# Layer 2's probabilities turned by 32x32 blocks and a trip through DRAM, in a redesigned four-layer graph attention kernel

## The edit

The change has two parts.

The first is a redesign of steps in all layers. In layers 0 and 3 VectorE now does one add with a minimum for each graph, and the leaky function moves to ScalarE as a Prelu activation; the maxima come from tiny operations on [128 x 2]. In layer 1 the scores and minima come from one operation, and the row term is added to the mask on GpSimd. The layer norm's multiply by gamma, its add of beta and the residual sum of layer 2 move to GpSimd. Gamma, beta and two biases are loaded as broadcast rows instead of being spread by TensorE, and the setup products and all five step lists are new.

The second concerns layer 2's probabilities of pairs 0 to 6. VectorE turns the 32x32 blocks of each quad in place, SyncE's queue stores each quad (256 KB) to a DRAM tensor, and when all four quads are stored, four transfers of 256 KB load them back with the blocks in turned places. TensorE's transposes and ScalarE's copies are gone for those pairs. Pair 7 is turned as before.

```diff
+BLOCK = 32
+BLOCKS = P // BLOCK
+TURNED2 = tuple(range(0, 7))
...
+        kept_probs2 = nc.dram_tensor("kept_probs2", [BLOCKS, BLOCK, BLOCKS, QUADS, C * G * BLOCK], F32).ap()
...
+        def in_blocks(buf, pair, j, c, g):
+
+            return at(buf, pair)[:, j].rearrange("p c g n -> p (c g n)").rearrange("p (b k i) -> p k b i", b=BLOCKS, i=BLOCK)[:, c * G + g]
+
+        def te2_block(pair, j, c, g):
+
+            if pair in TURNED2:
+                return in_blocks(te2, pair, j, c, g)
+            return at(te2, pair)[:, j, c, g, :].rearrange("p (b i) -> p b i", i=BLOCK)
+
+        def ptm2_block(pair, j, c, g):
+
+            if pair in TURNED2:
+                return at(ptm2, pair).rearrange("p j c g n -> p (j c g n)")\
+                    .rearrange("p (a k i) -> p k a i", a=BLOCKS, i=BLOCK)[:, (j * C + c) * G + g]
+            return at(ptm2, pair)[:, j, c, g, :]
...
+            def keep_quad2(j):
+                def emit(pair):
+                    sp.wait_ge(s["probs_turned2"], turns2[f"tp2_{j}", pair])
+                    if turned_count(pair) > 1:
+                        sp.wait_ge(s["swapped2"], 16 * BLOCKS * (turned_count(pair) - 1))
+                    sp.dma_start(kept_probs2[:, :, :, j].rearrange("a i b x -> (a i) b x"),
+                                 at(te2, pair)[:, j].rearrange("p c g n -> p (c g n)").rearrange("p (b x) -> p b x", b=BLOCKS))\
+                      .then_inc(kept2[j], 16)
+                return emit
+
+            def load_swapped2(pair):
+                for kept in kept2:
+                    sp.wait_ge(kept, 16 * turned_count(pair))
+                read_out(sp, made["pv2"], pair, "ptm2")
+                for b in range(BLOCKS):
+                    rows_of = at(ptm2, pair)[b * BLOCK:(b + 1) * BLOCK].rearrange("p j c g n -> p (j c g n)")
+                    sp.dma_start(rows_of.rearrange("p (a x) -> p a x", a=BLOCKS),
+                                 kept_probs2[:, :, b].rearrange("a i j x -> i a (j x)")).then_inc(s["swapped2"], 16)
+
...
+            def load_rows(pair):
+                sp.dma_start(flat(rows[:, GAMMA:]), ins["later_rows"].broadcast_to([P, len(LATER_ROWS) * D])).then_inc(s["rows_loaded"], 16)
...
-                for j in range(QUADS):
-                    ready(pe, drained[f"pt2_{j}"], pair)
+                if pair in TURNED2:
+                    pe.wait_ge(s["swapped2"], 16 * BLOCKS * turned_count(pair))
+                else:
+                    for j in range(QUADS):
+                        probs_turned_by_pe(pe, drained[f"pt2_{j}"], pair)
                 take_bank(pe, "pv2", pair)
                 bank = bank_of("pv2", pair)
                 for c in range(C):
                     for g in range(G):
                         for j in range(QUADS):
                             last = pe.matmul(bank[j * HD:(j + 1) * HD, (c * G + g) * P:(c * G + g + 1) * P],
-                                             at(v2, pair)[:, g, (c * QUADS + j) * HD:(c * QUADS + j + 1) * HD], at(ptm2, pair)[:, j, c, g, :],
+                                             at(v2, pair)[:, g, (c * QUADS + j) * HD:(c * QUADS + j + 1) * HD], ptm2_block(pair, j, c, g),
                                              start=True, stop=True)
...
+            def leaky_logits(n):
+
+                def emit(pair):
+                    ready(act, drained[f"kb{n}"], pair)
+                    ready(act, s[f"qk{n}"], pair)
+                    read_out(act, s[f"exp{n}"], pair, "lk")
+                    for g in range(G):
+                        last = act.activation(at(lk[n], pair)[:, g, :], at(lk[n], pair)[:, g, :], ACT.Prelu, scale=-1.0,
+                                              bias=at(qk[n], pair)[:, g, 0:1], alpha=SLOPE)
...
+            def masked_columns(n, least_done):
 
                 def emit(pair):
                     ready(dve, made[f"kb{n}"], pair)
+                    ready(dve, s["neg0"], pair)
+                    read_out(dve, s[f"leaky{n}"], pair, "lk")
+                    read_out(dve, least_done, pair, "small")
+                    dve.nop(nofuse=True)
+                    for g in range(G):
+                        last = dve.tensor_tensor_reduce(
+                            at(lk[n], pair)[:, g, :], bank_of(f"kb{n}", pair)[:, g * P:(g + 1) * P], at(neg0, pair)[:, g, :],
+                            -1.0, HUGE, ALU.add, ALU.min, at(ntop[n], pair)[:, g:g + 1])
+                    last.then_inc(drained[f"kb{n}"], 1)
...
-                    read_out(dve, exp_done, pair, "lk")
-                    for g in range(G):
-                        last = dve.scalar_tensor_tensor(out=at(lk[n], pair)[:, g, :],
-                                                        in0=bank_of(f"kb{n}", pair)[:, g * P:(g + 1) * P],
-                                                        scalar=at(qk[n], pair)[:, g, 0:1], in1=at(neg0, pair)[:, g, :],
-                                                        op0=ALU.add, op1=ALU.add)
-                    last.then_inc(drained[f"kb{n}"], 1)
-                return emit
-
-            def leaky_logits(n, leaky_done, max_done, exp_done):
-
-                def emit(pair):
-                    ready(dve, drained[f"kb{n}"], pair)
-                    dve.scalar_tensor_tensor(out=flat(at(lk[n], pair)), in0=flat(at(lk[n], pair)), scalar=SLOPE,
-                                             in1=flat(at(lk[n], pair)),
-                                             op0=ALU.mult, op1=ALU.max).then_inc(leaky_done, 1)
-                    ready(dve, leaky_done, pair)
+                    read_out(dve, max_done, pair, "small")
+                    dve.tensor_tensor(at(least[n], pair), at(ntop[n], pair), at(qk[n], pair)[:, :, 0], ALU.subtract)\
+                       .then_inc(least_done, 1)
+                return emit
...
+            def leaky_maximum(n, least_done, max_done, exp_done):
+
+                def emit(pair):
+                    ready(dve, least_done, pair)
                     read_out(dve, exp_done, pair, "small")
-                    dve.tensor_reduce(at(nmax[n], pair), at(lk[n], pair), AX_X, ALU.max, negate=True).then_inc(max_done, 1)
-                return emit
-
-            def masked_scores1(pair):
+                    dve.scalar_tensor_tensor(out=at(nmax[n], pair), in0=at(least[n], pair), scalar=SLOPE, in1=at(least[n], pair),
+                                             op0=ALU.mult, op1=ALU.min).then_inc(max_done, 1)
+                return emit
...
+            def scores_and_minima1(pair):
                 ready(dve, made["s1"], pair)
-                ready(dve, s["row1"], pair)
-                ready(dve, s["neg1"], pair)
+                ready(dve, s["mask1"], pair)
                 read_out(dve, s["exp1"], pair, "lk")
+                read_out(dve, s["flag1"], pair, "small")
+                dve.nop(nofuse=True)
                 for g in range(G):
-                    last = dve.scalar_tensor_tensor(out=at(lk[1], pair)[:, g, :], in0=bank_of("s1", pair)[:, g * P:(g + 1) * P],
-                                                    scalar=at(row1, pair)[:, g:g + 1], in1=at(neg1, pair)[:, g, :],
-                                                    op0=ALU.add, op1=ALU.add)
+                    last = dve.tensor_tensor_reduce(
+                        at(lk[1], pair)[:, g, :], bank_of("s1", pair)[:, g * P:(g + 1) * P], at(neg1, pair)[:, g, :],
+                        -1.0, HUGE, ALU.add, ALU.min, at(nmax[1], pair)[:, g:g + 1])
                 last.then_inc(drained["s1"], 1)
...
+            def normal_rows1(pair):
+                ready(dve, s["rstd1"], pair)
+                read_out(dve, s["scaled1"], pair, "gam1")
                 for g in range(G):
-                    last = dve.scalar_tensor_tensor(out=at(gam1, pair)[:, g, :], in0=at(sum1, pair)[:, g, :],
-                                                    scalar=at(mean1, pair)[:, g, 0:1], in1=row(GAMMA),
-                                                    op0=ALU.subtract, op1=ALU.mult)
...
                 def emit(pair):
                     ready(dve, made[f"sc{j}"], pair)
                     ready(dve, drained["cb2"], pair)
-                    read_out(dve, made[f"pt2_{j}"], pair, "te2")
+                    te2_read(dve, j, pair)
                     read_out(dve, exp2_done[j], pair, "small")
                     dve.nop(nofuse=True)
                     for c in range(C):
                         for g in range(G):
                             last = dve.tensor_tensor_reduce(
-                                at(te2, pair)[:, j, c, g, :], bank_of(f"sc{j}", pair)[:, (c * G + g) * P:(c * G + g + 1) * P],
-                                at(pair_bias2, pair)[:, g, :], -1.0, HUGE, ALU.add, ALU.min, at(nmax2, pair)[:, j, c, g:g + 1])
+                                te2_block(pair, j, c, g),
+                                bank_of(f"sc{j}", pair)[:, (c * G + g) * P:(c * G + g + 1) * P].rearrange("p (b i) -> p b i", i=BLOCK),
```

(192 more changed lines are left out.)

302 lines of the change are left out of this document (137 added, 165 removed), and 68 rows, old and new, of tables (BANKS, PRODUCTS, RINGS, SEMAPHORES).

## The program it belongs to

```python
# layers 0 and 3
feat_proj = x @ W + b
logits = q(feat_proj)[:, :, None] + k(feat_proj)[:, None, :]
masked = logits + (1.0 - adj) * NEG_INF
masked = where(masked >= 0, masked, 0.01 * masked)
x = softmax(masked) @ feat_proj + x
# layer 1: one head, masked scores, then a layer norm
attn = softmax(where(adj == 0, -1e18, (x @ Wq + bq) @ (x @ Wk + bk).T / 16))
x = x + (attn @ x) @ Wc
x = (x - mean(x)) * rsqrt(var(x) + 1e-5) * gamma + beta
# layer 2: 8 heads of 32
scores = einsum('bihd,bjhd->bhij', Q, K) / sqrt(32)
scores = scores + (soul_bias + log(adj + 1e-9))[:, None]
out = einsum('bhij,bjhd->bihd', softmax(scores), V)
x = out + x
```

## Baseline

| what | before |
|---|---|
| time, median of 2 runs | 216.26 us (209.53 and 222.99) |
| profiled execution, its own time | 208.79 us |
| its span on the slowest core | 207.0 us |
| spans of the 8 cores | 201.2 to 207.0 us |
| TensorE (PE) busy | 189.6 us, 92% |
| VectorE (DVE) busy | 163.6 us, 79% |
| ScalarE (ACT) busy | 145.4 us, 70% |
| GpSimd (POOL) busy | 43.5 us, 21% |
| DMA packets, bytes | 10030, 9.89 MB |
| DMA queue 1: packets, share of 16 engines | 9856, 15.0% |

### Its profile

The page is one execution under the profiler, slowest core; times in us unless marked ns, Lnnn a source line. Parts: engine busy times, 40 slices in busy tenths (PEclk is TensorE's granted clock), DMA queues, the critical chain, the costliest instruction groups (busy, mean ns, idle before and its releaser), DMA issues. The chain is left out here.

```text
span 207.0 us, 5647 instructions; the slowest of 8 cores (201.2 to 207.0 us)
## 1 busy us (share of the span) xinstructions
PE 189.6 (92%) x1770; PEld 174.9 (84%) x1770; DVE 163.6 (79%) x646; ACT 145.4 (70%) x521; POOL 43.5 (21%) x49
## 2 busy tenths in 40 slices
PE   7975999997999997999999999999999999888663
PEld 7964999996989997899989999899889989667541
DVE  0336269799999899998889999998798998685571
ACT  2216346743549998999899867589989999996230
POOL 0008423836600124322142121020120100000000
PEclk9997579999999999999999999999999999999875
DMA  5798133000000020040400020001000001010102
GB/s 142 209 256 291 34 101 103 2 3 0 0 3 2 3 76 5 2 130 0 130 3 5 0 76 5 0 0 55 5 0 0 3 25 32 0 54 2 52 14 90
DMA packets 10030, 9.89 MB, mean 48 GB/s; under 512 B 656, under 2 KB 8976, under 8 KB 10000
## 3 DMA queue, kind: packets, MB, share of 16 engines
q1 hardware_dynamic: 9856, 9.26, 15.0%
q10 hardware_dynamic: 144, 0.26, 0.3%
HBM read 7.42 MB, written 2.10 MB: 46 GB/s over the span
## 5 line engine op out<-in xcount | busy, mean ns | idle before, releaser
L744 ACT ACTIVATE te_sb<-te_sb,nmax 128x128 f32<-128x128 f32 x128 | 49.6, 394 | 0.2
L1043 DVE CUSTOM_DVE_ANT_0 te_sb<-ps,pair_bias_sb 128x128 f32<-128x128 f32 x128 | 28.6, 284 | 0.4 <-PE ps L556 0.3
L744 ACT ACTIVATION_READ_ACCUMULATOR te_sb<-te_sb,nmax 128x1 f32 x128 | 24.7, 193 | 0.0
L691 ACT ACTIVATE e_sb<-leaky_sb,nmax 128x128 f32<-128x128 f32 x48 | 18.8, 396 | 7.7 <-DVE nmax L928 4.4
L677 ACT ACTIVATE xhi<-ps 128x512 fp32r<-128x512 f32 x24 | 14.1, 597 | 14.2 <-PE ps L463 14.0
L532 PE MATMUL ps<-fp_sb,pt_sb 128*128 128x256 f32 x64 | 18.6, 416 | 1.3 <-ACT pt_sb L701 1.3
L860 DVE TENSOR_TENSOR xlo<-ps,xhi 128x512 fp32r<-128x512 f32 x24 | 16.4, 682 | 3.0 <-ACT xhi L677 2.7
L724 ACT ACTIVATE ptm_sb<-ps 128x512 f32<-128x512 f32 x32 | 17.7, 596 | 1.5 <-PE ps L567 1.4
L567 PE MATMUL ps<-table,te_sb 128*128 128x128 f32 x128 | 17.9, 274 | 0.7 <-ACT ptm_sb L724 0.5
L463 PE MATMUL ps<-table,x 128*128 128x128 f32 x96 | 14.9, 283 | 3.3 <-DVE x L1028 1.7
L1160 POOL TENSOR_TENSOR xt_sb<-xhi,xlo 128x512 f32<-128x512 f32 x8 | 10.8, 1348 | 30.2 <-DVE xlo L860 27.1
(11 more groups left out here) (129 smaller groups left out, 533.3 us busy)
## 6 DMA issues: line engine op xcount, KB each, us to landing
x<-in_x SPq DMA_DIRECT2D x8, 256.0 KB, 4.2
out<-y SPq DMA_DIRECT2D x8, 256.0 KB, 2.2
xt<-in_x_turned SPq DMA_DIRECT2D x7, 256.0 KB, 6.6
adj<-in_adj SPq DMA_DIRECT2D x8, 128.0 KB, 2.9
w_2v<-in_W_v_and_gate SPq DMA_DIRECT2D x1, 258.0 KB, 8.4
xt<-in_x_turned ACTq DMA_DIRECT2D x1, 256.0 KB, 3.6
w<-in_fc_w_t SPq DMA_DIRECT2D x1, 256.0 KB, 4.7
te_sb<-in_Wq_t SPq DMA_DIRECT2D x1, 256.0 KB, 7.2
```

The lines of the kernel that those rows point to most:

```text
L691: last = act.activation(at(e[n], pair)[:, g, :], at(lk[n], pair)[:, g, :], ACT.Exp, bias=at(nmax[n], pair)[:, g:g + 1], accum_out=at(rsum[ ...
L744: last = act.activation(at(te2, pair)[:, j, c, g, :], at(te2, pair)[:, j, c, g, :], ACT.Exp, scale=-1.0, bias=at(nmax2, pair)[:, j, c, g:g ...
L1043: last = dve.tensor_tensor_reduce(at(te2, pair)[:, j, c, g, :], bank_of(f"sc{j}", pair)[:, (c * G + g) * P:(c * G + g + 1) * P], at(pair_b ...
```

## Expected

TensorE, busy 189.6 of 207.0 us, was taken to bound the kernel. From 209.5 us, less 12.3 for transposes, plus 4 of new waiting, it predicted about 201 us, range 190 to 213.

## On the chip

Change in run time: +18.6%.

The changed kernel takes 246.56 us (median of 11 runs, 244.54 to 253.99), the kernel before 208.14 us (median of 10 runs). The ratio is 1.186, 95% interval 1.180 to 1.192: 18.6% slower. (The ratios compare undisturbed runs alone, and the 216.26 us given for the kernel before ahead of the result is the median of one disturbed and one undisturbed run.)

A forecast was written before the change was run, and what follows sets the result against it.

The forecast's parts named there:

- TensorE gets back 12.3 us of transposes: Layer 2, pairs 0 to 6: removing 112 of 128 probability transposes gives TensorE back 12.3 us on the chain.
- ScalarE comes out about even: ScalarE loses 28 copies, 16.7 us, and gets 32 Prelu activations at up to 0.40 us, 12.7 us.
- VectorE stays under TensorE, at 173 us at the most: VectorE loses 15.9 us, gets 28 block transposes, 25 us, from 163.6 to at most 173 us; TensorE 177.
- Some 9 us lie between the last exponential and the weighted sum: Turned pairs' trip through DRAM: some 9 us with the turn, mostly hidden behind about one pair's steps.
- The price of a load: Loads bringing a turned pair back: four per pair, 4.2 us each when alone in its queue.
- The term of 4 us: New waiting for the trip in the early pairs: 0.5 us or so each, 4 us in all.
- The strongest way to the other side: Late loads: TensorE waits 2.5 us or more in seven pairs; 17 us less 12.3 saved gives 214 us.
- A time slower by over 2%: Whole kernel: outcome given 0.18, against 0.64 for faster by over 2% and 0.18 for within 2%.

## Review

### Why the prediction was wrong

The main cause of the measured slowdown is one wait. Between the last exponential of a pair and its weighted sum the new step lists leave TensorE about 8 us of other work (7.8 to 8.5 us in pairs 0 to 4 with the wait taken away), and the turn, the stores and the loads of 1 MB take 12.0 to 13.9 us in those pairs. So TensorE stands 4.2 to 5.7 us before each of seven sums, 33.6 us in all on the slowest core, and behind each stand it runs at half its clock. With that wait alone taken away, every transfer still made, the kernel fell from 246.6 to 208.7 us. It fell to 204.9 us once a wait that this experiment had itself made, before the last pair's sum, was gone too.

Point by point, each step of the forecast and what was measured:

- TensorE gets back 12.3 us of transposes: borne out. Without the wait it is busy 176.0 to 178.0 us on the slowest core, against 189.6 before. But 24 small setup products are gone with the 112 transposes (1634 TensorE instructions in place of 1770), so the transposes' own share was not measured apart. In the changed kernel the gain doesn't show (188.8 us), as some 12 us of slower work at the lower clock take its place.
- ScalarE comes out about even: right, 142.4 against 145.4 us, with a Prelu at 395 ns as priced from the exponential.
- VectorE stays under TensorE, at 173 us at the most: right with room. A block turn of 128x512 took 690 ns (18.7 us in all, not 25), and VectorE is busy 155.8 us. GpSimd went from 43.5 to 77.7 us.
- Some 9 us lie between the last exponential and the weighted sum, about one pair's steps hide most of it, and 0.5 us of waiting is left for each pair, 4 us in all: this is the step that failed, by the length of the trip. The parts it names, a turn of 0.9 us, a store of 2.2 and a load of 4.2, add up to 7.3 us. In pair 3 the last turn ended 0.8 us after the last exponential, the last store landed 3.9 us later, and the four loads took 9.1 us: 13.9 us in all. The price of a load was that of a 256 KB load of x in the kernel before, but here four go out together and need 7.6 to 9.1 us from the first issue to the last landing. The work that hides the trip came out near what the forecast implies (9 - 0.5 = 8.5 us, against 7.8 to 8.5), but by luck: it was never counted from the step lists, and a pair's steps are some 25 us of the span (204 us for eight pairs), while the sum is placed soon after the exponentials. The term of 4 us measured 33.6.
- The clock was no term of the sum at all. After 6 us nearly idle the granted clock was 0.50 for 4 us. Filling the waits with useless products, which shortened no wait, brought the time from 246.6 to 234.6 us, so the clock cost 12 us. The Trainium skill, "TensorE: Matmul & The Clock Gate", section "HAM oscillation — how this bites in real kernels", describes such a kernel, in which each wait for a DMA sends TensorE back to the slow clock and the next stretch starts cold. The trace agrees with it: on the slowest core all seven sums behind a wait took 1.93 us, where the same products took 1.08 us without one.
- The strongest way to the other side is that the loads land late, 2.5 us or more in each of seven pairs, which gives 214 us: the right mechanism with half its size and without the clock. A time slower by over 2% had been given 0.18.

What makes the trip too long for its place is its bytes, or the packets that go with them. With a quarter of the bytes in the same 56 transfers, and the wait on them kept, the kernel took 205.2 us, and the trip 6.7 to 9.2 us in pairs 0 to 4, in place of 12.0 to 13.9. The Trainium skill, "SBUF — State Buffer", section "Door 1: The DMA port swizzle", states that a transfer on 32 partitions reaches fewer ports than one on 128, measured there at 189 against 328 GB/s for 1 MiB. Each of the four loads here writes 32 partitions; an estimate from that page is 5.5 against 3.2 us for their 1 MB. No run here shows this. The loads landed after 5.5 us and the stores, which read 128 partitions, after 3.1, but the loads of x, which write 128 partitions, took 6.7 us in the same kernel, and no run changed the partitions alone.

Even without the wait the kernel would not have reached the predicted 201 us. It took 204.9 us, 1.5% under the kernel before, where 12.3 us had been set free. On the slowest cores TensorE's idle time was 25.1 us (202.7 - 177.6) with the trip left out against 17.4 us (207.0 - 189.6) before. Most of that growth lies between the weighted sums of the first and the last pair: that stretch takes 112.9 us without the trip and 113.7 before, at a granted clock of 1.00 in both, and TensorE is idle for 10.0 us of it against 3.6. So most of what the transposes gave back went into other idle time of the redesigned lists. Which of their steps is to blame was not isolated, and the redesign was not run with all transposes on TensorE.

### What to carry to other kernels

When work moves from an engine to a detour through memory, count two lengths: the detour with all its transfers in flight at once, from the end of the producer to the last landing, and the work that the instruction lists put between producer and consumer. Only the excess costs, but it costs in full, at every turn, and on TensorE an excess like the 4.2 to 5.7 us here costs again as a slower clock afterwards. To tell a wait from the traffic that causes it, keep the traffic and let the consumer read something that is ready early.

### What the runs showed that was not expected

- 14 MB more through DRAM in 56 transfers for each core cost about 1 us at most when nobody waited for them: 204.87 us with nearly all of them, 204.85 us with none.
- Useless matrix products in a wait made the changed kernel 4.8% faster (246.6 to 234.6 us).
- A product of ones that took 0.46 us in the warm-up at the start took half of that (2.17 us for nine) in the middle of the kernel. The clock column shows 1.00 for the start too, but the first clock record in the changed kernel's trace is at 6.2 us, after the warm-up products, so the column says nothing about them. The filling had been sized by the 0.46 us.
- In the last two turned pairs the trip took 16.9 and 20.0 us from the last exponential to the last landing. Pair 6's first store was issued only at 202.6 us, when pair 5's loads had landed, as both use the same DRAM tensor.
